# A selective-scan kernel: seven of sixteen products dt\*u\*B of each slot move to GpSimd, and B and C are broadcast in float32

### Which function is being tuned?

```python
ssm = jnp.einsum('btd,ed->bte', u, xproj_w)
dt_r, Bm, Cm = (ssm[..., :R], ssm[..., R:R + N], ssm[..., R + N:])
dt = jax.nn.softplus(jnp.einsum('btr,dr->btd', dt_r, dtproj_w) + dtproj_b)
A = -jnp.exp(A_log)
...
dA = jnp.exp(dt[..., None] * A)
dBu = (dt * u)[..., None] * Bm[:, :, None, :]
def step(h, inp):
    dA_t, dBu_t, C_t = inp
    h = dA_t * h + dBu_t
    return (h, jnp.einsum('bdn,bn->bd', h, C_t))
...
return ys.swapaxes(0, 1) + u * Dp
```

### What was edited?

VectorE keeps the products dt\*u\*B of nine states of a slot (0, 1, 2, 4, 6, 8, 10, 12, 14) and GpSimd computes those of the other seven (3, 5, ..., 15) from a copy of the broadcast B that ScalarE makes in SBUF. GpSimd issues the product of state n+2 ahead of the two state products of state n. B and C stay in float32: TensorE broadcasts them from 32-row tiles of the projection's output, and the bfloat16 casts (three pieces of ScalarE) and residual subtractions (two pieces of VectorE) of each slot are gone. B for GpSimd goes through the same PSUM bank (4) as C. The ring of C copies has four buffers where it had two, and TensorE adds the products of state n-2 in its step n where it added those of n-1.

```diff
-PD = 7
+PD = 5
-ACT_PIECE_AT = (1, 2, 4, 6, 4, 7, 5, 7, 8, 9, 10, 11, 12, 13)
-DVE_PIECE_AT = (6, 11, 20, 22, 28, 29, 30)
+ACT_PIECE_AT = (1, 4, 6, 5, 7, 8, 9, 10, 11, 12, 13)
+DVE_PIECE_AT = (20, 22, 28, 29, 30)
+POOL_DRIVEN = (3, 5, 7, 9, 11, 13, 15)
+VEC_DRIVEN = (0, 1, 2, 4, 6, 8, 10, 12, 14)
...
-        CR_SCAN, CR_DBU, CR_HC, CR_YACC, CR_CC, CR_YOUT = 4, 4, 4, 4, 2, 3
+        CR_SCAN, CR_DBU, CR_HC, CR_YACC, CR_CC, CR_YOUT, CR_PD = 4, 4, 8, 4, 2, 3, 2
...
         def scan_pool(pool, l):
...
                     for j in range(2 * NS):
                         n = j // 2
+                        m = n + 2
+                        if j % 2 == 0 and m in POOL_DRIVEN:
+
+                            if m == POOL_DRIVEN[0]:
+                                pool.wait_ge(pre_dve, PD * (13 * l + s) + 5)
+                            pool.wait_ge(ccopied, bp_at(l, s, m) + CR_CC)
+                            pool.wait_ge(scanned, 32 * S + 2 * l + 2 * m - 6 + CR_SCAN)
+                            nc.gpsimd.tensor_tensor(
+                                dbup[ring_p(si, m)].rearrange("p (h t) -> p h t", h=2),
+                                dtu[si % 2].rearrange("p (h t) -> p h t", h=2),
+                                bsb[ring_p(si, m)].unsqueeze(1).broadcast_to([128, 2, TC]),
+                                ALU.mult).then_inc(pool_dbu, 1)
...
-                        nc.gpsimd.tensor_tensor(prod[j % 4], HB[:, j, :], csb[n % 2],
+                        nc.gpsimd.tensor_tensor(prod[j % 4], HB[:, j, :], csb[n % 4],
                                                 ALU.mult).then_inc(hc_done, 1)
...
         def rep_b(pe, l, s, n, q):
...
-            nc.tensor.matmul(bank(2), sel[:, n % NS:n % NS + 1].broadcast_to([128, 128]),
-                             bcs[q], start=True, stop=True).then_inc(brep, 1)
+            rows = slice(64, 96)
+            nc.tensor.matmul(bank(2), selc[rows, n2:n2 + 1].broadcast_to([32, 128]),
+                             ssm[(q + n // NS) % 2][rows], start=True, stop=True).then_inc(brep, 1)
...
         def rep_c(pe, l, s, n, q):
...
-            nc.tensor.matmul(bank(4), sel[:, m:m + 1].broadcast_to([128, 128]),
-                             bcs[q], start=True, stop=True).then_inc(crep, 1)
+            rows = slice(96, 128)
+            m = NS + n2
+            nc.tensor.matmul(bank(4), selc[rows, m:m + 1].broadcast_to([32, 128]),
+                             ssm[(q + n // NS) % 2][rows], start=True, stop=True).then_inc(crep, 1)
+
+        def rep_bp(pe, l, s, n, q):
+            pe.wait_ge(ccopied, bp_at(l, s, n) - 1 + CR_CC)
+            rows = slice(96, 128)
+            nc.tensor.matmul(bank(4), selc[rows, n:n + 1].broadcast_to([32, 128]),
+                             ssm[q][rows], start=True, stop=True).then_inc(crep, 1)
...
         def scan_pe(pe, l):
...
-                        if n < NS - 1:
+                        if n % 2 == 0:
                             rep_b(pe, l, s, n + 2, q)
+                        if n + 3 in POOL_DRIVEN:
+                            rep_bp(pe, l, s, n + 3, q)
                         if n in PE_PIECE_AT:
-                            pre_pe(pe, l, s + 1, PE_PIECE_AT.index(n))
-                        if n >= 1:
-                            sum_state(pe, l, s, n - 1)
+                            pre_pe(pe, l, s + 1, 1 - q, PE_PIECE_AT.index(n))
+                        if n >= 2:
+                            sum_state(pe, l, s, n - 2)
+                    sum_state(pe, l, s, NS - 2)
                     sum_state(pe, l, s, NS - 1)
...
+        def copy_bp(act, l, s, si, n):
+
+            act.wait_ge(crep, bp_at(l, s, n))
+            act.wait_ge(pool_dbu, NP * (12 * l + s) + POOL_DRIVEN.index(n) - 1 + CR_PD)
+            nc.scalar.activation(bsb[ring_p(si, n)], bank(4), ACT.Identity).then_inc(ccopied, 1)
...
                         if n > 1:
                             decay(act, l, s, si, 2 * n + 1, q)
+                        if n + 2 in POOL_DRIVEN:
+                            copy_bp(act, l, s, si, n + 2)
...
         def pre_dve_piece(dve, l, slot, q, piece):
...
-                nc.vector.tensor_tensor(res[lo], ssmf[lo], b[lo], ALU.subtract).then_inc(pre_dve, 1)
-            elif piece == 1:
-                dve.wait_ge(bc_cast, 3 * p + 2)
-                nc.vector.tensor_tensor(res[hi], res[hi], b[hi], ALU.subtract).then_inc(pre_dve, 1)
...
         def scan_dve(dve, l):
...
-                        if half == 1 and n + 1 < NS:
-                            drive(dve, l, s, n + 1, q)
+                        if half == 1 and n + 1 in VEC_DRIVEN:
+                            drive(dve, l, s, si, n + 1, q)
                         dve.wait_ge(da_ready, 388 * l + 32 * s + j + 1)
-                        dve.wait_ge(dbu_done, 16 * S + n + 1 + CR_DBU)
+                        if n in VEC_DRIVEN:
+                            dve.wait_ge(dbu_done, NV * S + v_at(n) + 1 + CR_DBU)
+                            driven = dbu[ring_v(si, n)]
+                        else:
+                            dve.wait_ge(pool_dbu, NP * S + POOL_DRIVEN.index(n) + 1 + CR_PD)
+                            driven = dbup[ring_p(si, n)]
                         nc.vector.tensor_tensor_scan(
-                            HB[:, j, :], decay_bank(si, j), dbu[n % 2][:, half * TC:(half + 1) * TC],
+                            HB[:, j, :], decay_bank(si, j), driven[:, half * TC:(half + 1) * TC],
                             0.0 if first else HB[:, j, TC - 1:TC], ALU.mult,
                             ALU.add).then_inc(scanned, 1)
```

More of the change, by code:

```diff
@@ L46 @@
 PE_PIECE_AT = (0, 2, 4)
-ACT_PIECE_AT = (1, 2, 4, 6, 4, 7, 5, 7, 8, 9, 10, 11, 12, 13)
-DVE_PIECE_AT = (6, 11, 20, 22, 28, 29, 30)
+ACT_PIECE_AT = (1, 4, 6, 5, 7, 8, 9, 10, 11, 12, 13)
+DVE_PIECE_AT = (20, 22, 28, 29, 30)
+POOL_DRIVEN = (3, 5, 7, 9, 11, 13, 15)
+VEC_DRIVEN = (0, 1, 2, 4, 6, 8, 10, 12, 14)
+NP, NV = len(POOL_DRIVEN), len(VEC_DRIVEN)
+COPIES = SLOTS * (NS + NP) + 1
+VREPS = SLOTS * NV + 1
 V_PREG, V_PREB, V_POSTG, V_POSTB, V_NFW, V_G0, V_B0 = range(7)
@@ L95, in fusion_program @@
         prod = [scan_buffer(TC) for _ in range(2)]
-        ssmf = scan_buffer(TC)
-        bcs = [scan_buffer(184).bitcast(bf16)[:, 0:TC] for _ in range(2)]
+        ssm = [scan_buffer(TC) for _ in range(2)]
         dt_ = [scan_buffer(UW) for _ in range(2)]
@@ L102, in fusion_program @@
         hn2 = sb("hn2", [128, max(SLOTS * SW, BATCH * AW)])
+        dbup = [hn2[:, 1113 * i + 4:1113 * i + 4 + UW] for i in range(2)]
+        bsb = [hn2[:, 1113 * i + 738:1113 * i + 738 + TC] for i in range(2)]
+        csb += [hn2[:, 1113 * i + 4:1113 * i + 4 + TC] for i in range(2, 4)]
         LG = hn2[:, 0:AW * BATCH].rearrange("p (q b w) -> p q b w", q=2, b=2)
@@ L111, in fusion_program @@
         spl = nb[:, 6 * TC:6 * TC + UW]
-        res = nb[:, 5 * TC:6 * TC]
         prod += [nb[:, 2 * TC:3 * TC], nb[:, 8 * TC:9 * TC]]
@@ L230, in fusion_program @@
         outp_ready, z_updated = sem("outp_ready"), sem("z_updated")
-        pre_mm, pre_act, bc_cast, pre_dve = sem("pre_mm"), sem("pre_act"), sem("bc_cast"), sem("pre_dve")
+        pre_mm, pre_act, pre_dve = sem("pre_mm"), sem("pre_act"), sem("pre_dve")
         brep, crep, ccopied = sem("brep"), sem("crep"), sem("ccopied")
+        pool_dbu = sem("pool_dbu")
         da_ready, dbu_done, scanned = sem("da_ready"), sem("dbu_done"), sem("scanned")
@@ L274, in _, with c_at, bp_at, v_at @@
             sp.wait_ge(stored, 96)
+        def c_at(l, s, n):
+            return COPIES * l + (NS + NP) * s + n + min(n // 2, NP) + 1
+        def bp_at(l, s, n):
+            return COPIES * l + (NS + NP) * s + n + POOL_DRIVEN.index(n)
+        def v_at(n):
+            return VEC_DRIVEN.index(n)
+        def ring_p(si, n):
+            return (NP * si + POOL_DRIVEN.index(n)) % 2
+        def ring_v(si, n):
+            return (NV * si + VEC_DRIVEN.index(n)) % 2
         def scan_pool(pool, l):
@@ L284, in scan_pool @@
                         n = j // 2
+                        m = n + 2
[9 more added lines that the diff above has]
+                                ALU.mult).then_inc(pool_dbu, 1)
                         if j % 2 == 0:
-                            pool.wait_ge(ccopied, 193 * l + 16 * s + n + 1 + CR_CC)
+                            pool.wait_ge(ccopied, c_at(l, s, n) + CR_CC)
                         pool.wait_ge(y_acc, 32 * S + j - 3 + CR_YACC)
                         pool.wait_ge(scanned, 32 * S + 2 * l + j + 1 + CR_SCAN)
-                        nc.gpsimd.tensor_tensor(prod[j % 4], HB[:, j, :], csb[n % 2],
+                        nc.gpsimd.tensor_tensor(prod[j % 4], HB[:, j, :], csb[n % 4],
                                                 ALU.mult).then_inc(hc_done, 1)
@@ L358, in rms_pe, with pre_pe @@
                             last.then_inc(proj_ready, 1)
-        def pre_pe(pe, l, slot, piece):
+        def pre_pe(pe, l, slot, q, piece):
             p = 13 * l + slot
@@ L371, in pre_pe @@
```

(109 more changed lines are left out.)

### What did one profiled run look like?

One profiled execution on the slowest core, in us unless ns is written; L12 is line 12 of the kernel. 1 busy time (PEld: TensorE's weight loads), 2 busy tenths in 40 slices (PEclk: granted clock), 3 DMA queues, 4 the chain that ended last, 5 costly groups with the idle time before them and its releaser, 6 DMA issues.

```text
span 1948.9 us, 25273 instructions
## 1 busy us (share of the span) xinstructions
PE 1449.9 (74%) x5768; PEld 772.1 (40%) x5768; DVE 1441.9 (74%) x2052; ACT 1040.0 (53%) x2097; POOL 810.5 (42%) x804
## 2 busy tenths in 40 slices
PE   8767667666667678666666666676759969999959
PEld 4433333333333334333333333333433328569732
DVE  1339999999999963499999999999445462831256
ACT  0656666666666645666666666666234433501124
POOL 0006667666667640266676666766400010000000
PEclk9989999999999999899999999999979986997779
DMA  6000000000000000000000000000100000001000
GB/s 253 1 0 1 1 1 1 1 2 1 1 1 1 0 1 0 1 1 1 1 1 1 2 1 1 1 2 1 46 1 1 1 0 1 1 1 40 1 1 24
DMA packets 3755, 19.16 MB, mean 10 GB/s; under 512 B 1369, under 2 KB 2393, under 8 KB 2649
## 3 DMA queue, kind: packets, MB, share of 16 engines
q1 hardware_dynamic: 3611, 17.60, 2.5%
HBM read 16.47 MB, written 1.13 MB: 9 GB/s over the span
## 4 chain that ended last, share of the span: by engine, by line
PE 34%; DVE 32%; issue 16%; ACT 9%; POOL 7%; DVEq 1%; POOLq 0%; DMA 0%; ACTq 0%
DVE big L1127 12%; DVE big L1153 10%; ACT psum L846 6%; POOL nb L289 5%; PE psum L355 5%; PE psum L661 3%; PE psum L405 2%; PE psum L466 2%; PE psum L481 2%; DVE big L1310 2%; PE psum L651 2%; PE psum L442 2%; PE psum L386 2%; PE psum L677 2%; PE psum L707 2%
## 5 line engine op out<-in xcount | busy, mean ns | idle before, releaser
L1153 DVE TENSOR_TENSOR_SCAN big<-psum,big 128x367 f32<-128x367 f32 x768 | 700.6, 944 | 5.0 <-ACT psum L846 3.4
L289 POOL TENSOR_TENSOR big<-big 128x367 f32<-128x367 f32 x384 | 390.7, 1020 | 416.2 <-DVE big L1153 397.3
L846 ACT ACTIVATE psum<-big,mw 128x367 f32<-128x367 f32 x776 | 440.6, 568 | 136.2 <-DVE big L1153 94.1
L289 POOL TENSOR_TENSOR nb<-big 128x367 f32<-128x367 f32 x384 | 363.2, 946 | 170.1 <-DVE big L1153 162.9
L386 PE MATMUL psum<-big,sel 128*128 128x367 bf16 x386 | 128.4, 333 | 338.0 <-DVE big L1127 332.3
L405 PE MATMUL psum<-nb,cst 128*128 128x367 f32 x768 | 279.0, 480 | 24.1 <-POOL nb L289 24.1
L405 PE MATMUL psum<-big,cst 128*128 128x367 f32 x768 | 283.0, 480 | 0.7
L853 ACT ACTIVATE big<-psum 128x367 f32<-128x367 f32 x386 | 183.3, 475 | 179.2 <-PE psum L393 104.1
L386 PEld LDWEIGHTS psum<-big,sel 128*128 128x128 bf16 x386 | 37.2, 96 | 527.7 <-DVE big L1127 517.3
L1127 DVE TENSOR_TENSOR big<-big,psum 128x734 f32<-128x734 f32 x192 | 172.2, 897 | 8.6 <-PE psum L386 6.1
L1127 DVE TENSOR_TENSOR big<-dtu,psum 128x734 f32<-128x734 f32 x192 | 172.2, 897 | 6.2 <-PE psum L386 5.8
(11 more groups left out here) (220 smaller groups left out, 2111.0 us busy)
## 6 DMA issues: line engine op xcount, KB each, us to landing
big<-in_x SPq DMA_DIRECT2D x4, 2176.0 KB, 18.5
mw<-in_mw SPq DMA_DIRECT2D x2, 852.0 KB, 17.9
big<-in_e SPq DMA_DIRECT2D x1, 1682.5 KB, 7.0
big<-in_e SPq DMA_DIRECT2D x1, 1364.0 KB, 6.6
out_h<-H SPq DMA_DIRECT2D x6, 183.5 KB, 1.9
big<-in_inp SPq DMA_DIRECT2D x1, 1024.0 KB, 16.5
big<-in_mphi SPq DMA_DIRECT2D x1, 768.0 KB, 10.6
big<-in_w SPq DMA_DIRECT2D x1, 289.1 KB
```

The source lines that it names most:

```text
L289: nc.gpsimd.tensor_tensor(prod[j % 4], HB[:, j, :], csb[n % 2], ALU.mult).then_inc(hc_done, 1)
L846: nc.scalar.activation(decay_bank(si, j), dt_[q][:, half * TC:(half + 1) * TC], ACT.Exp, scale=col(l, M_A + half * NS + n)).then_inc(da_re ...
L1153: nc.vector.tensor_tensor_scan(HB[:, j, :], decay_bank(si, j), dbu[n % 2][:, half * TC:(half + 1) * TC], 0.0 if first else HB[:, j, TC - 1 ...
```

### What were the times without the change?

| what | value |
|---|---|
| median of 3 runs | 1960.07 us (1954.33 to 1962.94) |
| profiled execution: its time, its span | 1951.05 us, 1948.9 us |
| TensorE matmul busy | 1449.9 us, 74% |
| VectorE busy | 1441.9 us, 74% |
| ScalarE busy | 1040.0 us, 53% |
| GpSimd busy | 810.5 us, 42% |
| mean granted TensorE clock | 0.943 |
| VectorE L1127, product dt\*u\*B, 128x734 | x384, 897 ns |
| TensorE L386, bfloat16 broadcast of B, 128x367 | x386, 333 ns |
| ScalarE L853, copy of the broadcast C, 128x367 | x386, 475 ns |
| VectorE L1092 and L1095, the subtractions of the split (350 to 650 us) | 914 ns and 539 ns, once a slot each |

### What happened to the run time?

The kernel now needs 10.5% more time.

The changed kernel takes 2166.22 us (2159.56 to 2171.4) against 1959.68 us before: ratio 1.1055, 95% interval 1.1016 to 1.1094. It is about 207 us slower. The profiled execution took 2171.4 us.

A forecast was written before the change was run, and what follows sets the result against it. GpSimd (about 44 us a slot) and TensorE (43 us), nearly full in lockstep, were to bound the kernel; with boundary losses about 45.8 us a slot, 24 x 1.5 = 36 us saved, giving 1924 us, range 1860 to 1985 us.

The forecast's parts named there:

- VectorE is the limit, and seven products and two subtractions leave it: VectorE in the 24 scan slots: 47.3 us a slot falls to about 40.3; 168 us would go were it still the limit.
- A float32 matmul costs TensorE 0.62 us, 70 of them 43 us a slot: TensorE in each scan slot: with float32 broadcasts priced like the sums, 70 matmuls at 0.62 us make 43 us.
- TensorE runs at full clock: TensorE in the scan slots: an unstated assumption; the prediction has no term for a clock fall.
- The strongest way to slower: 0.7 us a matmul, 49 us a slot, 2001 us: TensorE, with waits on the broadcasts' single bank: 70 matmuls at 0.7 us, 41 us more, 2001 us; slower had chance 0.24.
- GpSimd about 44 us a slot, 1.5 to 2 us lost at the boundary: GpSimd in each slot: 33 us plus 11.3 for seven products, about 44; ScalarE's wait at slot boundaries loses 1.5 to 2.
- 45.8 us a slot, 1924 us: All scan slots: GpSimd and TensorE nearly full in lockstep, 1.5 us saved in each of 24 slots, 36 us altogether.

### Why was the prediction wrong?

**The main cause.** The kernel became 207 us slower because TensorE became the limit (82% of the chain that ended last, 34% before), and most of that comes from the shape of the new float32 broadcasts. With the same float32 broadcasts taken from all 128 rows and not from 32-row tiles the kernel took 2007.9 us: 158 us of the 207 are the tile shape. With bfloat16 broadcasts and GpSimd's products it took 1983.55 us: float32 as such, less the casts and subtractions that it saves, cost another 24 us. The last 26 us, down to the 1957.37 us of the kernel before in the same session, go with the products on GpSimd and what came with them: the copies of B through the bank of C, the later sums, and a fall of the clock for 3.4 us in most slots.

**Two things make the 32-row shape dear.** The first is the switch between 32-row broadcasts and 128-row sums. TensorE's step repeats for each pair of a slot's 16 states, with four such switches. At each the trace shows weight loads idle for 0.52 us and TensorE some 0.2 us longer: a broadcast ahead of a sum goes from 0.61 to 0.81 us, two sums from 1.24 to 1.43 us. Four times 0.19 us are 0.76 us, nearly the whole way from 5.15 us for a pair with 128 rows to 5.93 us. Eight pairs would make 6 us a slot, but a slot at full clock grew by only about 2.5 us (below): with 128 rows TensorE is not always full, and in the slot shown it waits 0.81 us for a copy of ScalarE and 0.59 us for a product of GpSimd. The Trainium skill, TensorEngine Tiling (Array Packing), section Key Properties, says that a change of the tiling mode drains TensorE; this trace agrees in kind and prices it at 0.2 us. The same page of the Trainium skill says that different tiles can work in parallel. That too is seen: a broadcast of B and one of C ran together in 0.9 us. But TensorE then waited 0.56 us for the copy out of the PSUM bank that C shares with GpSimd's B, so nothing was won by it.

The second is the clock. At a slot's start TensorE does only broadcasts, with a gap of 1.1 us. With 32-row tiles the granted clock then fell to 0.5 (1.2 GHz) in every slot, for 7 to 17 us in the 20 ordinary slots (without the loop's jump and the change of layer); with 128 rows, at the same gap, it stayed at 1.00 in all of these. The price shows in the changed kernel's own slots. With 6.8 us at half clock a slot took mostly 54.5 us, with 17.1 us it took 58.7: about 0.41 us more for each microsecond at half clock. Carried on to no fall, that gives an estimate of 51.7 us. The run with six more 128-row matmuls in the gap bears it out: its 13 ordinary slots at full clock took 51.6 to 51.7 us, and the kernel 2110.32 us, less than the changed kernel's 2166.22 although work was added. The ordinary slots of the changed kernel took 56.35 us on the average, those with 128 rows everywhere 49.18. So of the 7.2 us that the tile shape adds to a slot the clock is about 4.7 us and the switches with their waits about 2.5 us. Over 20 slots that is 94 us and 50 us; the other 15 us or so of the 158 lie mainly in the two slots with the loop's jump and at the change of layer, and are not split. The clock is thus the larger part. With just the first five broadcasts of a slot on 128 rows the slots without a fall took 52.0 us, in line with this, and the kernel 2102.54 us, as some later falls were left.

**Point by point.**

- *VectorE is the limit, and seven products and two subtractions leave it.* Right. VectorE's busy time fell from 1441.9 to 1343.8 us, and it waited instead. (The two subtractions were taken at 1.3 us a slot; their rows before sum to 1.45.)
- *A float32 matmul costs TensorE 0.62 us, 70 of them 43 us a slot.* This step failed. The 0.62 us were read from sums that follow one another with all 128 rows, and they hold for just that: with 128-row broadcasts a matmul takes 0.61 us from one start to the next. The new broadcasts have another shape and stand between sums, where one takes 0.81 us and two sums 1.43 us in place of 1.24. The price of a switch was not asked for; it would have needed a row with 32-row matmuls, which the kernel before had none of, so the range should have been wider upward.
- *TensorE runs at full clock.* Assumed without a word, because the clock of the scan was 1.00 before. It fell to half in every slot, which cost about 4.7 us an ordinary slot, the largest single term that the sum lacked.
- *The strongest way to slower: 0.7 us a matmul, 49 us a slot, 2001 us.* It named the right engine, and the kernel with 128-row broadcasts measured it: 49.1 us a slot, 2007.9 us. But there the reason is not 0.7 us a matmul, but 0.61 us and waits, so the agreement of the numbers is luck. The measured time lies another 158 us above this rival.
- *GpSimd about 44 us a slot, 1.5 to 2 us lost at the boundary.* The work was right: 43.0 us a slot with the broadcasts back in bfloat16. The loss was mis-sized: there GpSimd waits 4.8 us a slot. GpSimd and VectorE slow each other at the end of a slot, where three of VectorE's SBUF-only softplus pieces took 1.41, 1.47 and 2.21 us on the average (0.89 to 0.92 before), and ScalarE's decays for the next slot stand behind those pieces. The Trainium skill, GPSIMD Engine Reference, section Specifications, says that GpSimd shares its SBUF interfaces with VectorE and contends with VectorE instructions that have two SBUF inputs; the stretched pieces agree.
- *45.8 us a slot, 1924 us.* Even with the broadcasts back in bfloat16 a slot took 47.8 us, no less than the 47.7 of before. Eleven of the 26 us by which that kernel is slower lie in the two slots in which the loop jumps back (54.6 and 54.5 us, against 47.7 and 50.0 before). With 128-row broadcasts TensorE stands 2.79 us in issue there, with half the clock behind it. Eight fetches of instructions by DMA ran around it within 8 us, where elsewhere in the scan one comes in some 10 us; but the kernel before has such a cluster too, and its first such slot was no longer than the others. Why these slots became longer is not shown.

### What carries over to other kernels?

Before work is taken from a full engine, add up what each other engine will do *in its new form*, and price a new form (another tile shape, another type) from a row of that form or give it a wide upward range. In this kernel a matmul on 32 rows between matmuls on 128 paid 0.2 us at each change of shape, and a short stretch of nothing but 32-row matmuls with a gap lost the clock for 7 to 17 us after it; look for both when few-row matmuls are mixed in. Here one engine was to be relieved by 15% while another came to 90% of its old pace (GpSimd, 43.0 of 47.8 us a slot), and the waits between them at the seams took what was won.

### What was not expected of the hardware?

- Float32 broadcasts on 32 rows were dearer than on 128 rows: 0.81 against 0.61 us ahead of a sum, both at full clock.
- About 4.7 of the 7.2 us that the 32-row tiles added to an ordinary slot were the clock: 11.3 us a slot stood at half clock, on the average, after a start of 32-row broadcasts alone.
- The same float32 broadcast from 128 rows cost little over bfloat16: 24 us in 24 slots, 1 us a slot, with the casts and subtractions gone in exchange. TensorE's busy time in 100 us went from 71.3 to 93.0 us: it had that much room.
- Five 32-row matmuls at a slot's start, among 128-row ones in the rest of it, brought the clock down in 17 of 20 ordinary slots: 51.0 to 51.4 us instead of 48.4 to 48.7.
- In the changed kernel VectorE's two-input softplus pieces of 734 columns went from 0.9 to 1.44 and 1.57 us beside GpSimd's state products, and a 734-column product of GpSimd from 1.61 to 2.42 us beside a piece that itself took 1.01 us.
